# Token lists of a routed layer from one-hot products on TensorE instead of 4-byte indirect stores, with a later second norm and a reordered prologue

## What was changed

The stores, the zeroing and the load are gone. For each of the 64 (tile, choice) pairs of 128 tokens, the row number is split into a remainder modulo 128 and a quotient. VectorE makes the one-hot of the remainder (128x128) and two one-hots of the quotient (128x78), one scaled by the tile number and one by the token's number in the tile; PE multiplies them and adds up eight pairs in a bank, in eight groups `RI`, seven slots apart. The sums are put together into `rtk`. The rows of a block are now stored in plain order, 128 a tile. The slot `xt` opens for weights after the last `RI`.

Besides: `T_X` goes from 3 to 12, so norms, transposes and hidden products of the chunks from the second on stand nine slots later; the first expert blocks are planned from slot 414 instead of 426; copies of first-use weights are loaded and stored in another order in the prologue; a block's transposed rows wait for all `xscr` stores; the reload of an input tile is issued one slot later.

```diff
+    for u in range(NRI):
+        put(ri_slot(u), ("RI", u, 0, 0, None, 1))
...
-T_X, L_P, T_EX0, T_EX = 3, 92, 426, 884
+T_X, L_P, T_EX0, T_EX = 12, 92, 414, 884
...
+def ri_slot(u):
+    return ln_slot(NCH - 1) + 38 + 7 * u
+
+
+NRI = 8
...
-X6 = (gslot(("RK", 0, 0, 0)) + 4, CSLOT[0] - 20)
+X6 = (ri_slot(NRI - 1) + 5, CSLOT[0] - 20)
...
+DVE_EV2 += [(ri_slot(u) - 3, ("oneh", u)) for u in range(NRI)]
...
-POOL_EV += [(gslot(("RK", 0, 0, 0)) + 4 + n, ("id", n)) for n in range(2 * NT)]
...
-POOL_EV += [(-59, ("wbp",)), (-3, ("cmat",))]
+POOL_EV += [(-59, ("wbp",)), (-6, ("cmat",))]
...
-            POOL_EV.append((max(_t + 3, -3) if _t > -40 else _t, ("cast", _p)))
-        _SP.append((_use + 1 if _use > -4 else -12 if _id in (P_U, P_U + 1) else 2,
+            POOL_EV.append((max(_t + 3, -4 if _use > 5 else -60) if _t > -40 else -58 if _id in (P_DL, P_DL + 1) else _t,
+                            ("cast", _p)))
+        _SP.append((_use + 1 if _use > -4 or _id in (P_U, P_U + 1) else
+                    -34 if _id in (P_CV, P_CV + 1) else -17 if _id == P_DL else 2,
                     ("store", _p)))
...
-    _SP.append((max(norm_slot(*divmod(XPREV[_q], 4)) + 1, -6), ("xt", _q)))
+    _SP.append((max(norm_slot(*divmod(XPREV[_q], 4)) + 2, -6), ("xt", _q)))
...
+                    elif kind == "RI":
+                        need(t, "PE", s_oneh, c + 1)
+                        for n in range(8):
+                            ins = t.matmul(ps[:, 0:4 * NBK], one_p[:, n, :], one_m[:, n, :],
+                                           start=(n == 0), stop=(n == 7))
...
+                def one_hots(u):
+
+
+                    if u:
+                        need(v, "DVE", s_grp, GI[("RI", u - 1, 0, 0)] + 1)
+                    io = cst[:, C_IO:C_IO + 128]
+                    n0 = 8 * u
+                    v.tensor_tensor(one_p, io.unsqueeze(1).broadcast_to([128, 8, 128]),
+                                    plo[:, n0:n0 + 8].unsqueeze(2).broadcast_to([128, 8, 128]),
+                                    ALU.is_equal)
+                    for n in range(8):
+                        h = phi[:, n0 + n:n0 + n + 1]
+                        v.tensor_scalar(one_m[:, n, 0:2 * NBK], io[:, 0:2 * NBK], h,
+                                        float((n0 + n) // 2), ALU.is_equal, ALU.mult)
+                        ins = v.scalar_tensor_tensor(
+                            one_m[:, n, 2 * NBK:], io[:, 0:2 * NBK], h,
+                            cst[:, C_PK:C_PK + 1].broadcast_to([128, 2 * NBK]),
+                            ALU.is_equal, ALU.mult)
+                    v.drain().then_inc(s_oneh, 1)
...
-                def token_of_row(n):
-
-                    T, k = divmod(n, 2)
-                    need(gp_, "POOL", s_tab, 1)
-                    need(gp_, "POOL", s_rz, 16)
-                    gp_.indirect_dma_start(rtok_h, at(idx[:, k, T:T + 1]), tk[:, T:T + 1], None
-                                           ).then_inc(s_id_row, 16)
```

More of the change, by code:

```diff
@@ L222 @@
 DVE_EV2 = [
-     (gslot(("RK", 0, 0, 0)) - 2, ("pre",)), (gslot(("RK", 0, 0, 0)) + 2, ("tab",))]
+     (ri_slot(NRI - 1) + 3, ("rtk",)), (gslot(("RK", 0, 0, 0)) - 2, ("pre",)), (gslot(("RK", 0, 0, 0)) + 2, ("tab",))]
+DVE_EV2 += [(ri_slot(u) - 3, ("oneh", u)) for u in range(NRI)]
 for _t, _e in DVE_EV2:
@@ L277 @@
 _SP.append((2, ("xfl", 0)))
-_SP.append((6, ("rz", 0)))
-_SP.append((gslot(("RK", 0, 0, 0)) + 6 + 2 * NT, ("rtk", 0)))
 _SP += [(gslot(("HB",) + key) + 3, ("hst", n)) for key, n in HQ.items()]
@@ L299 @@
 C_PK = C_JJ + NBK
-C_TK = C_PK + 16
-N_CST = C_TK + NT
+C_IO = C_PK + 16
+N_CST = C_IO + 128
 def _pk(w):
@@ L341, in pack_inputs @@
     cst[:, C_JJ:C_JJ + NBK] = np.arange(NBK)
-    cst[:, C_TK:C_TK + NT] = np.arange(128)[:, None] + 128 * np.arange(NT)[None, :]
+    cst[:, C_IO:C_IO + 128] = np.arange(128)
     cst[:, C_PK:C_PK + 16] = np.arange(128)[:, None] + 128 * np.arange(16)[None, :]
@@ L394, in build @@
     htok_h = nc.dram_tensor("htok", [TC * NCH, D], BF16, kind="Internal").ap()
-    rtok_h = nc.dram_tensor("rtok", [NBK * BLK, 1], U32, kind="Internal").ap()
     orow_h = nc.dram_tensor("orow", [NBK * BLK, D], BF16, kind="Internal").ap()
@@ L475, in build @@
         endr = T("endr", [128, 8], F32)
-        tk = T("tk", [128, NT], U32)
         rtk = T("rtk", [128, NBK, 2], U32)
@@ L505, in build @@
         cst = xt[:, 1, 0:N_CST]
+        xtf = xt[:].rearrange("p a d -> p (a d)")
+        one_p = xtf[:, 0:512].bitcast(BF16).rearrange("p (n r) -> p n r", n=8)
+        one_m = xtf[:, 512:512 + 8 * NBK * 2].bitcast(BF16).rearrange("p (n b) -> p n b", n=8)
+        plo, phi = xtf[:, 1536:1600], xtf[:, 1600:1664]
+        racc = xtf[:, 1664:1664 + 4 * NBK]
         def xn_of(c):
@@ L522, in build @@
         s_hst = [sem("s_hst%d" % r) for r in range(2)]
-        s_id_row, s_rz, s_rtk = sem("s_id_row"), sem("s_rz"), sem("s_rtk")
-        s_rzm = sem("s_rzm")
+        s_oneh, s_rtk = sem("s_oneh"), sem("s_rtk")
         s_rows = [sem("s_rows%d" % r) for r in range(4)]
@@ L575, in ring_free @@
                 if SLOT_OF[p] == RING:
-                    need(eng, tag, s_tab, 1)
+                    need(eng, tag, s_rtk, 1)
                 return
@@ L767, in group @@
                     elif kind == "RT":
+                        for r in range(2):
+                            need(sc, "ACT", s_xst[r], 16 * (NCH // 2))
                         if c >= 2:
@@ L830, in event @@
                         need(sc, "ACT", s_aev, A_IDX[GI[("EX", j, t, 1)]] + 1)
-                        sc.dma_start(orow_h[BLK * j:BLK * (j + 1), :]
-                                     .rearrange("(p t) d -> p t d", t=2)[:, t, :], orow[:, o, :]
+                        n = 2 * j + t
+                        sc.dma_start(orow_h[128 * n:128 * (n + 1), :], orow[:, o, :]
                                      ).then_inc(s_or[o], 16)
@@ L897, in _ @@
                 v.memset(acc[:].rearrange("p q d -> p (q d)")[:, 0:2048], 0.0).then_inc(s_hz, 1)
-                v.memset(rtk[:].rearrange("p j t -> p (j t)").bitcast(F32), 0.0).then_inc(s_rzm, 1)
                 def conv_weights():
@@ L962, in group @@
                         return
+                    elif kind == "RI":
+                        if c:
+                            need(v, "DVE", s_vev, V_IDX[GI[("RI", c - 1, 0, 0)]] + 1)
+                            ins = v.tensor_tensor(racc, racc, ps[:, 0:4 * NBK], ALU.add)
+                        else:
+                            ins = v.tensor_copy(racc, ps[:, 0:4 * NBK])
                     elif kind == "HA" or (kind == "SI" and b == 0):
@@ L1091, in block_table, with token_table @@
                                              pk[:, h:h + 1].broadcast_to([128, NBK]), ALU.add))
-                    link(v.tensor_copy(tk[:], cst[:, C_TK:C_TK + NT]))
-                    v.sem_inc(s_tab, 1)
+                    pr = pos[:, :, 0:2]
+                    hi = phi.rearrange("p (t k) -> p t k", k=2)
+                    lo = plo.rearrange("p (t k) -> p t k", k=2)
+                    link(v.tensor_scalar(hi, pr, 1.0 / 128, -63.5 / 128, ALU.mult, ALU.add))
+                    link(v.tensor_scalar(hi, hi, 12582912.0, None, ALU.add))
+                    link(v.tensor_scalar(hi, hi, 12582912.0, None, ALU.subtract))
+                    link(v.scalar_tensor_tensor(lo, hi, -128.0, pr, ALU.mult, ALU.add))
+                    v.sem_inc(s_tab, 1)
+                def one_hots(u):
[15 more added lines that the diff above has]
+                    v.drain().then_inc(s_oneh, 1)
+                def token_table():
+                    need(v, "DVE", s_vev, V_IDX[GI[("RI", NRI - 1, 0, 0)]] + 1)
+                    v.scalar_tensor_tensor(rtk[:].rearrange("p j t -> p (j t)"),
+                                           racc[:, 0:2 * NBK], 128.0, racc[:, 2 * NBK:],
+                                           ALU.mult, ALU.add).then_inc(s_rtk, 1)
                 def event(ev):
@@ L1138, in event @@
                         block_table()
+                    elif ev[0] == "oneh":
+                        one_hots(ev[1])
+                    elif ev[0] == "rtk":
+                        token_table()
                     elif ev[0] == "gate":
@@ L1181, in at @@
                     return bass.IndirectOffsetOnAxis(i, 0)
-                def token_of_row(n):
-                    T, k = divmod(n, 2)
-                    need(gp_, "POOL", s_tab, 1)
-                    need(gp_, "POOL", s_rz, 16)
-                    gp_.indirect_dma_start(rtok_h, at(idx[:, k, T:T + 1]), tk[:, T:T + 1], None
-                                           ).then_inc(s_id_row, 16)
                 def rows_in(q):
                     j, t = divmod(q, 2)
-                    need(gp_, "POOL", s_rtk, 16)
+                    need(gp_, "POOL", s_rtk, 1)
                     for r in range(2):
@@ L1261, in _ @@
                                           ).then_inc(s_wex[p], 16)
-                        elif ev[0] == "id":
```

(1 more changed line is left out.)

## What the kernel has to compute

```python
xn = layernorm(x)                          # x: (16, 2048, 1024)
u, v = split(xn @ in_proj_w.T, 2)
delta = softplus(u @ delta_proj_w.T)
B = (u @ b_proj_w.T).reshape(.., 8, 16)
uconv = silu(causal_conv4(u))
h = exp(delta * A) * h + delta * uconv * B  # scan over 2048 steps, 16 states
y = (h . c_param) * silu(v)
shared = swiglu(xn @ w_shared_in) @ w_shared_out
top_val, top_idx = top_k(softmax(xn @ w_gate), 2)   # 8 experts
hid = swiglu(xn @ w1_shared)
routed = sum over e of wdense[:, e] * (hid @ w2[e])
out = x + y + shared + routed
```

## Baseline

| | |
|---|---|
| time, median of 3 | 2483.0 us (2482.95 to 2493.58) |
| profiled execution | 2487.37 us; slowest core's span 2484.7 us (core 1) |
| spans of cores 0 to 7 | 2475.1, 2484.7, 2387.4, 2438.5, 2431.2, 2449.5, 2402.4, 2420.8 us |
| busy share of core 1's span | PE 69%, DVE 70%, ACT 53%, POOL 62% |
| scans on DVE (line 1161) | 768 of 1272 ns and 256 of 1212 ns, 1262.2 us in all |
| DMA | 137,561 packets, 553.53 MB, mean 223 GB/s; 31,122 packets under 512 B |

### Its profile

One profiled execution on the slowest core, in us unless ns is written; L12 is line 12 of the kernel. 1 busy time (PEld: TensorE's weight loads), 2 busy tenths in 40 slices (PEclk: granted clock), 3 DMA queues, 4 the chain that ended last, 5 costly groups with the idle time before them and its releaser, 6 DMA issues.

```text
span 2484.7 us, 34759 instructions; the slowest of 8 cores (2387.4 to 2484.7 us)
## 1 busy us (share of the span) xinstructions
PE 1720.0 (69%) x8595; PEld 727.4 (29%) x8595; DVE 1739.7 (70%) x2071; ACT 1326.7 (53%) x2085; POOL 1540.3 (62%) x1411
## 2 busy tenths in 40 slices
PE   6338676787778773446258988798878977965564
PEld 2113232333323331112124433343333433421121
DVE  5049676988878884236377777577767866867898
ACT  3135355646765552125146665566556745756664
POOL 0136455555565545358476987688767866877796
PEclk9659898999889896677689999899989988987776
DMA  6799799897789869989878889789978998979986
GB/s 120 162 248 257 172 249 244 202 271 228 185 217 256 231 158 73 99 92 87 134 216 244 273 279 297 245 255 290 295 224 272 304 279 231 257 244 290 274 242 215
DMA packets 137561, 553.53 MB, mean 223 GB/s; under 512 B 31122, under 2 KB 40722, under 8 KB 95762
## 3 DMA queue, kind: packets, MB, share of 16 engines
q1 hardware_dynamic: 95684, 367.48, 56.3%
q0 software_dynamic: 28144, 153.95, 26.2%
q10 hardware_dynamic: 13536, 29.89, 3.4%
HBM read 480.65 MB, written 122.23 MB: 243 GB/s over the span
## 4 chain that ended last, share of the span: by engine, by line
DMA 32%; PE 26%; DVE 11%; issue 11%; ACT 6%; SPq 5%; another core or an unknown queue 4%; POOL 3%; DVEq 1%; ACTq 0%; POOLq 0%
PE pw L676 8%; DMA ddscr<-dd 7%; DVE hsc L1161 6%; DMA xn_r<-xscr 4%; DMA ring<-wsb 4%; PE pw L613 3%; DMA out<-xt 3%; PE pw L702 3%; PE pw L629 3%; PE pw L663 3%; DMA part<-acc 2%; DMA out<-area 2%; POOL dBu L1239 2%; SPq L1318 2%
## 5 line engine op out<-in xcount | busy, mean ns | idle before, releaser
L1239 POOL TENSOR_TENSOR dBu<-rep,bb 128x512 bf16<-128x512 bf16 x1024 | 1170.4, 1155 | 602.4 <-DVE hsc L1161 538.9
L1161 DVE TENSOR_TENSOR_SCAN hsc<-pdA,st,dBu 128x512 bf16<-128x512 f32 x768 | 958.7, 1272 | 303.2 <-ACT pdA L868 212.5
L868 ACT ACTIVATE pdA<-rep,A_sb 128x512 f32<-128x512 bf16 x1024 | 695.2, 687 | 602.1 <-DVE hsc L1161 556.5
L1161 DVE TENSOR_TENSOR_SCAN hsc<-pdA,dBu 128x512 bf16<-128x512 f32 x256 | 303.5, 1212 | 95.8 <-ACT pdA L868 53.7
L663 PE MATMUL pw<-ring,area 128*128 128x512 bf16 x992 | 251.1, 399 | 119.7 <-DVE acc L990 41.3
L702 PE MATMUL pw<-xn_r,ring 128*128 128x512 bf16 x992 | 265.7, 418 | 69.1 <-DVE acc L990 24.4
L676 PE MATMUL pw<-ring,area 128*128 128x512 bf16 x1056 | 259.6, 390 | 40.3 <-ACT area L770 23.6
L783 ACT ACTIVATE th<-pw 128x512 f32<-128x512 f32 x256 | 150.1, 589 | 96.7 <-PE pw L631 38.0
L688 PE MATMUL pw<-xn_r,ring 128*128 128x512 bf16 x416 | 119.3, 438 | 80.1 <-DMA ring<-wstream 36.9
L1229 POOL TENSOR_TENSOR dd<-uc,dd 128x512 bf16<-128x512 bf16 x64 | 73.7, 1152 | 161.7 <-ACT dd L856 161.6
L708 PE MATMUL pw<-ring,mid 128*128 128x512 bf16 x480 | 135.7, 434 | 51.5 <-DMA ring<-wsb 17.7
(11 more groups left out here) (154 smaller groups left out, 1951.2 us busy)
## 6 DMA issues: line engine op xcount, KB each, us to landing
ring<-wsb SPq DMA_DIRECT2D x117, 1024.0 KB
rep<-ddscr SPq DMA_DIRECT2D x256, 256.0 KB
bb<-bscr SPq DMA_DIRECT2D x256, 128.0 KB
orow<-area ACTq DMA_DIRECT2D x78, 256.0 KB
wsb<-ring SPq DMA_DIRECT2D x17, 1024.0 KB, 20.3
ddscr<-dd SPq DMA_DIRECT2D x256, 64.0 KB
acc<-x SPq DMA_DIRECT2D x8, 2048.0 KB, 15.7
wexb<-wex POOLq DMA_DIRECT2D x16, 1024.0 KB, 13.3
```

The lines of the kernel that those rows point to most:

```text
L868: sc.activation(pdA[:, j % 2, :], rep[:, G % 2, n % 4, 0, :], AF.Exp, scale=A_sb[:, G % 8, n:n + 1]).then_inc(s_da, 1)
L1161: v.tensor_tensor_scan(hsc[:, n, :], pdA[:, j % 2, :], dBu[:, j % NDB, :], init, ALU.mult, ALU.add).then_inc(s_scan, 1)
L1239: gp_.tensor_tensor(dBu[:, j % NDB, :], rep[:, G % 2, n % 4, 1, :], bb[:, G % 2, n // 4, :], ALU.mult).then_inc(s_dbu, 1)
```

## Forecast, written ahead of the run

It took one chain of 1,024 scans on VectorE as the bound, slowed by the stores' tiny packets. Without stores 2325, plus 25 one-hots, plus 5 weight slot, minus 20 start: 2335 us, range 2275 to 2400.

## On the chip

The kernel now needs 5.7% less time.

The changed kernel takes 2338.7 us (median of 4, 2335.0 to 2343.9) against 2483.0 us beside it; the ratio is 0.9434 with a 95% interval of 0.9397 to 0.9470: 144 us, 5.7% faster. In some runs of every kernel the cores of one half of the chip are a few per cent slower; ratios are between the other, undisturbed runs, and a time is the median of all runs unless it is called undisturbed. The spans of the cores lie between 2293.6 and 2342.3 us, closer together than before (2387.4 to 2484.7).

The account below looks back on a forecast made before the run.

Parts of the forecast that it names:

- the slow stretch: Slowest core, 900 to 1240 us: 80 scans in 340 us; without stores 163 to 174 us needed, gaining 166 to 177 us.
- the forecast's method: Scans made from 900 to 1240 us, priced at 0.46 to 0.49 per us; the rest of the 340 us is gained.
- The cost of the one-hots: Eight sets of VectorE comparisons, 5 us a set, 40 us in all, charged at 25 us.
- The discount: Charging 25 us for 40 us of one-hot work, since VectorE idles at times between 900 and 1240 us.
- The start: First 180 us, 10 scans, waiting on copies and second chunk's rows; later norm and earlier copies give back perhaps 20 us.
- the later norm or the copies: Postponed norm and earlier copies at the start, together perhaps 20 us given back, the copies themselves remaining.
- core 5: Core with 102 scans from 900 to 1240 us; gains only 118 to 132 us from 2449.5, ending about 2325 us.
- the forecast's sum for it: A core's end without stores, about 2325 us for core 5 or 2313 for core 1, plus 25, plus 5, minus 20.
- The way to a slower end: One-hot sets wait for PE groups, PE starves, postponed norm delays the expert stage: about 2510 us; slower 0.03.
- a starved ring: Part of the slower case: the late weight slot starves PE; no size of its own.
- The 5 us for the later spare weight slot: The spare weight slot opens some 60 scans later, charged at 5 us; the 64 small matmuls cost little.

## Afterwards

### Why the prediction was right

The forecast of 2335 us for a measured 2338.7 us rested on the right mechanism; three of its terms were each off by some 10 us and offset each other, which was luck. The main cause of the outcome is the removal of the 64 indirect stores of 4-byte token numbers: with the one-hot lists in their place and the order of work left as it was, the kernel took 2350.1 us against 2451.7 us (ratio 0.9618); with the stores left in and the order of work changed except for the earlier expert blocks, it took 2437.1 us (ratio 0.9967).

- **The stores slow other transfers, not GpSimd.** The forecast said that tiny packets fill the DMA engines and operands come late. The late operands are shown: the packets of the other queue took 545 ns each while the stores ran and 185 ns in the changed kernel, at like size. With every store cut from 128 to 16 numbers, but all 64 issued, the kernel took 2353.9 us (ratio 0.9620), and those packets 193 ns. So the cost goes with how many 4-byte numbers are moved; the issue, 55 us of GpSimd in that kernel, is not the main part of it. That the numbers' own packets fill the engines is not shown: of the recorded time the stores' queue had 13.3% and the other queue 80.5%, but the records do not count the 4-byte pieces, so work on them may be hidden in the long packets of the other queue. The Trainium skill, DMA: Bandwidth & Descriptors, "Issuing engines are not separate DMA queues", says that DMAs of different issuing engines run on the same 16 DMA engines and interleave; the trace agrees, since one queue's stores nearly tripled the other's packet time. Where between the DMA engines and the memory this arises, whether in the reads, the descriptors or the writes of the pieces, and whether a core suffers from its own stores or from those of the other seven, was not tried.
- **What the stores cost.** The forecast priced the slow stretch at the pace beside it, 0.46 to 0.49 scans per us, and took 158 us off the time (2483 to 2325). 144 us were gained in all; with the 33 us that the one-hots cost and the 8 us of the order, both measured in other sets of runs, the stores come to an estimated 169 us. Side by side on one chip the kernel with the stores and the new order took 2437.1 us and the one with a fixed list in place of both stores and one-hots 2301.0 us: 136 us. In the former the slowest core made 102 scans in the stretch, for which the forecast's method gives 118 to 132 us. The method was good to some 15 us on the slowest core; the loss differs between the sets of runs, as the kernel before did (2483.0 us in one, 2451.7 us in another), while the changed kernel hardly did (2338.7 and 2334.7 us). Between the one-hots alone (2350.1 us) and the whole change lie 11 to 15 us, measured in different sets of runs; the order is worth some 8 of them, and what the earlier expert blocks give was not tried apart.
- **The cost of the one-hots was set too low**: 25 us for 40 us of VectorE work. The work was estimated rightly: the eight sets take 42 us of VectorE's time, 5.1 us a set where the forecast had 5. The discount was wrong. Doing the comparisons twice added 35 us of work and made the kernel 33 us slower (2367.8 against 2334.7 us); with a fixed list in their place it took 2301.0 us against 2338.7 and 2334.7 us in other sets of runs. VectorE does have idle time there, also without the stores: it was busy for 263 of 340 us with the fixed list and for 286 with the one-hots, so 23 of the 42 us went into idle time. But all cores made fewer scans, on average 144 in place of 162, which are 37 us at 98 in 200 us. In that stretch of the changed kernel the makers of the decay and drive tiles mostly wait for VectorE, so a set of one-hots plausibly holds back the chain and not VectorE alone; why the idle time did not make up for it was not tried.
- **The size of that work** came from neighbouring rows. In the changed kernel, core 1, 900 to 1080 us (busy us, mean ns | idle before):

```profile
L1138 DVE TENSOR_SCALAR xt<-xt 128x78 bf16<-128x78 f32 x64 | 23.2, 362 | 0.0
L1140 DVE SCALAR_TENSOR_TENSOR xt<-xt 128x78 bf16<-128x78 f32 x63 | 19.0, 302 | 0.0
L1133 DVE TENSOR_TENSOR xt<-xt 128x1024 bf16<-128x1024 f32 x8 | 9.7, 1210 | 0.0
```

  The wide comparison took 1.2 us and not 1.6, for a straight line through a 128x312 row carries its fixed part along. The 16 small ones of a set took 4.0 us from the first start to the last end and not 3.2, since their price of 0.2 us was taken from a half as wide tile and the first one of a set takes over 1 us. The two errors nearly cancel. The groups' busy times, 52 us in all, are more than the 42 us, since small comparisons of the two lines overlap in the record. The Trainium skill, VectorE: DVE Perf Modes, "The TRN2 errata — SBUF-src ops pay a fixed extra latency per instruction", gives an fp32 `tensor_tensor` add as (N + 151) / 0.96 ns, measured at 512 and 2048 elements; worked out for 312 and 1024 elements, as an estimate, that is 482 and 1224 ns. The traces' 483 and 1210 ns, of other two-input operations, agree.
- **The start was set too high**: 20 us. The order does bring 21 scans in place of 10 in the first 180 us, but 8 are left of these 11 by 900 us, and in the total the order with the stores in place is worth 8 us, with an interval from 18 us gained to 2 us lost. The forecast took an early lead at its full price. Whether the later norm or the copies make the lead was not tried apart.
- **The core that sets the end.** The forecast had a core that lost less during the stores, core 5, as the new last one. Without the stores the cores are nearly even (141 to 149 scans from 900 to 1240 us), and the last core changes from run to run: core 1 in two of the four runs, cores 2 and 6 in one each. In the profiled run core 5 ended at 2319.5 us, where the forecast's sum for it gives 2335, and core 1 at 2342.3 us, where the same sum gives 2323. So the number came out close by way of a core that did not set the end.
- **The way to a slower end**, in-order waits between VectorE and PE with a starved ring and a late expert stage, did not come: from 940 to 1228 us the longest wait of VectorE's scans on core 1 went from 34.7 us to 13.3 us, and from 1240 us on the pace is that of before, 97 scans in 200 us against 98. The 5 us for the later spare weight slot were not measured apart.

### What to carry to other kernels

When the DMA share is high and the traffic low, find what is being written in tiny pieces, and price it by the progress of the main loop in that stretch against its neighbours: here the stretch's 80 scans in 340 us told the loss to some 15 us. Judge it by the time per packet of the other queues, for the small writes' own queue looked cheap. And do not take new work on an engine as free because the engine idles at times: if the others wait for it, the work holds up the chain (35 us of added work, 33 us slower). Take the size of such work from the starts and ends in the timeline, for the busy times of groups that overlap add up to more (52 for 42 us).

### What was not expected of the hardware

Indirect stores of 128 numbers of 4 bytes, about one in 4.5 us on the slowest core, made the packets of another queue take 545 ns in place of 185 ns; with 16 numbers each, one in 2.4 us, they took 193 ns. The profile recorded some 2,200 packets in the stores' own queue in both cases. The small comparisons, mostly 249 and 287 ns long, had nine of 128 that took 1155 to 1227 ns on core 1: the first of each of the eight sets, and one right behind it. Each of them ended within 0.12 us of the end of a GpSimd product that ran beside it, and the products beside the wide comparison took 1.6 to 2.0 us in place of 1.16 us. Whether the one causes the other was not tried.
